# A decoder layer with 16 tiles: expert weights loaded per step, shares carried with the rows, clips and transposes moved, row pairs summed by TensorE

**Trace summary.** One profiled execution on the slowest core, in us unless ns is written; L12 is line 12 of the kernel. 1 busy time (PEld: TensorE's weight loads), 2 busy tenths in 40 slices (PEclk: granted clock), 3 DMA queues, 4 the chain that ended last, 5 costly groups with the idle time before them and its releaser, 6 DMA issues.

```text
span 474.3 us, 11072 instructions
## 1 busy us (share of the span) xinstructions
PE 334.3 (70%) x3287; PEld 260.9 (55%) x3287; DVE 248.0 (52%) x838; ACT 183.9 (39%) x458; POOL 128.8 (27%) x188
## 2 busy tenths in 40 slices
PE   4368197997988988988988987775516999990000
PEld 3356075765766766766765764643305888870000
DVE  5024054574575575575575575444421656563994
ACT  2032245544545545545545554333102555540000
POOL 6001001223223223223223223213210565562231
PEclk9778679999999999999999999879556999996555
DMA  2949825536436436436435534301053555533662
GB/s 89 229 86 290 182 73 100 96 97 131 82 101 129 82 101 136 77 98 135 84 93 133 93 80 86 68 11 35 33 111 90 155 167 159 163 109 122 182 188 73
DMA packets 144527, 53.95 MB, mean 114 GB/s; under 512 B 106896, under 2 KB 141072, under 8 KB 144240
## 3 DMA queue, kind: packets, MB, share of 16 engines
q1 hardware_dynamic: 129760, 37.43, 35.4%
q0 software_dynamic: 3408, 9.33, 5.8%
q10 hardware_dynamic: 11328, 6.82, 4.7%
HBM read 29.66 MB, written 21.78 MB: 108 GB/s over the span
## 4 chain that ended last, share of the span: by engine, by line
PE 33%; DVE 20%; issue 18%; DMA 9%; POOL 8%; SPq 5%; ACT 3%; DVEq 1%; POOLq 1%; ACTq 0%
DMA q_heads<-dqk 5%; PE U L662 4%; PE W L662 4%; PE W L457 3%; PE S L680 3%; PE K L480 3%; DVE ex L942 3%; POOL xs L890 3%; PE U L417 3%; PE K L483 2%; POOL rstd L872 2%; POOL rstdx L872 2%; ACT q_par L770 2%; DVE s_max L951 2%; SPq L311 2%
## 5 line engine op out<-in xcount | busy, mean ns | idle before, releaser
L872 POOL TENSOR_TENSOR rstd<-ve,neg_half 128x1 f32<-128x1 f32 x48 | 28.2, 588 | 174.9 <-DVE ve L978 142.5
L890 POOL DMA_INDIRECT xs<-x_pair,place x32 | 32.2, 1006 | 76.3 <-DVE place L1026 71.4
L922 POOL DMA_INDIRECT yd<-yg,to x39 | 37.4, 959 | 42.6 <-DVE to L1155 41.3
L424 PE MATMUL K<-xT_in,wqkv_sb 128*128 128x128 f32 x256 | 40.0, 304 | 8.4 <-DMA wqkv_sb<-wqkv_dram 6.1
L424 PEld LDWEIGHTS K<-xT_in,wqkv_sb 128*128 128x128 f32 x256 | 35.0, 210 | 14.0 <-issue 11.0
L417 PE MATMUL U<-ex,v 128*17 128x128 f32 x512 | 25.7, 288 | 22.9 <-DVE ex L942 22.9
L437 PE MATMUL Y<-k_blk,q_pairs 128*32 128x128 f32 x512 | 33.5, 414 | 7.8 <-ACT vs L700 7.0
L1031 DVE BATCH_NORM_STATS2 stx<-X 128x6 f32<-128x256 f32 x16 | 6.9, 432 | 59.7 <-PE X L573 59.7
L571 PE MATMUL X<-wo_sb,ctxnT 128*128 128x256 f32 x64 | 20.0, 439 | 17.1 <-ACT ctxnT L700 17.1
L417 PEld LDWEIGHTS U<-ex,v 128*17 128x17 f32 x512 | 9.6, 97 | 39.4 <-issue 30.1
L942 DVE TENSOR_SCALAR ex<-ex,ex_top 128x512 f32<-128x512 f32 x64 | 29.0, 479 | 3.4 <-issue 1.7
(11 more groups left out here) (181 smaller groups left out, 845.0 us busy)
## 6 DMA issues: line engine op xcount, KB each, us to landing
xg<-xs SPq DMA_DIRECT2D x39, 128.5 KB, 2.2
dqk<-qks ACTq DMA_DIRECT2D x16, 256.0 KB, 2.3
yy<-yd SPq DMA_DIRECT2D x16, 256.0 KB, 2.9
xT_in<-xT_dram SPq DMA_DIRECT2D x16, 128.0 KB, 2.1
dv<-vs ACTq DMA_DIRECT2D x16, 128.0 KB, 3.0
x_in<-x_dram SPq DMA_DIRECT2D x16, 128.0 KB, 2.1
ctxT_in<-ctxT_dram SPq DMA_DIRECT2D x16, 128.0 KB
q_heads<-dqk SPq DMA_DIRECT2D x64, 32.0 KB, 2.0
```

The costliest lines, as they stand in the source:

```text
L424: ins = nc.tensor.matmul(K[:, P * m:P * m + P], wqkv_sb[:, c, P * m:P * m + P], xT_in[:, c], start=(c == 0), stop=(c == KC - 1))
L872: return nc.gpsimd.tensor_tensor(o, i, neg_half[:], ALU.pow)
L890: nc.gpsimd.indirect_dma_start(out=xs.rearrange("n p d -> (n p) d"), out_offset=bass.IndirectOffsetOnAxis(ap=place[:, k:k + 1], axis=0), i ...
L922: nc.gpsimd.indirect_dma_start(out=yd.rearrange("n p d -> (n p) d"), out_offset=bass.IndirectOffsetOnAxis(ap=to[b][:], axis=0), in_=yg[b][ ...
```

**Starting point.**

| what | before |
|---|---|
| time, median of 3 runs | 475.29 us (475.0 to 480.08) |
| profiled execution, its own time | 476.17 us |
| its span | 474.3 us |
| TensorE busy | 334.3 us (70%) |
| VectorE busy | 248.0 us (52%) |
| ScalarE busy | 183.9 us (39%) |
| GpSimd busy | 128.8 us (27%) |
| mean granted TensorE clock | 0.874 |
| data moved by DMA | 53.95 MB |

**Task.**

```python
def _L0_attn_ref(x, wq, wk, wv, wo, inv_freq):
    ...
    scores = jnp.einsum('bshd,bstd->bsht', q, k) / jnp.sqrt(jnp.float32(HD))
    weights = jax.nn.softmax(scores, axis=-1)
    attn = jnp.einsum('bsht,bstd->bshd', weights, v)
    attn = attn.reshape(b, s, HIDDEN)
    return attn @ wo.T
...
def _L0_xattn_ref(...):
    scores = jnp.einsum('bhsd,bhtd->bhst', q, k) / scale
    scores = jnp.clip(scores, -50.0, 50.0)
    scores = jnp.where(attend, scores, -10000.0)
    scores = jnp.clip(scores, -50.0, 50.0)
    probs = jax.nn.softmax(scores, axis=-1)
    ctx = jnp.einsum('bhst,bhtd->bhsd', probs, v)
...
def _L0_ffn_ref(x, router_w, gate_proj, up_proj, down_proj):
    scores = jnp.einsum('btd,de->bte', x, router_w).astype(jnp.float32)
    routing_weights, routing_idx = jax.lax.top_k(jax.nn.softmax(scores, axis=-1), K)
    routing_weights = (routing_weights / jnp.sum(routing_weights, axis=-1, keepdims=True)).astype(x.dtype)
    ...
    act = jax.nn.silu(gate) * up
    expert_out = jnp.einsum('btef,efd->bted', act, down_proj)
    return jnp.einsum('bted,bte->btd', expert_out, combine_weights)
...
x = _layernorm(x + _L0_attn_ref(...))
x = _layernorm(x + _L0_xattn_ref(...))
x = _layernorm(x + _L0_ffn_ref(...))
```

**Change tried.** The expert weights and the spare rows are loaded in eight pieces, one expert in each of the steps 2 to 9. The attention weights are issued ahead of step -4, and x_in is issued after the fetches of q_heads and k_blk. Each routed row carries its share (halved) in a new column: exp of the gap on ScalarE, the reciprocal and the product on GpSimd. The slot's result is multiplied by that column as it leaves PSUM, and a buffer of xg is kept until then. The transposes of ctxn and their copy stand ahead of the second query projection and its copies. VectorE's clips of parts 1 and 0 of ex stand between ve2 and x2 of the step before. In the last stage TensorE sums the two rows through the identity into one of four PSUM banks, and VectorE adds x2.

```diff
@@ -36,9 +36,10 @@
 NR = 4
 REGION = B * P // P + 1
 SLOTS = TOP * B + E - 1
-SPARE = E - 1
+SPARE = E
 NB = 6
-DW = D + 1
+NF = 4
+DW = D + 2
 
 
 def decoder_layer(nc, x, xT, ctxT, mask, wqkv, wo, wq2, wk2, wv2, wo2, bq, bk, bv, bo, gamma,
...
+            sp.dma_start(wo_sb[:], wo).then_inc(l_attw, 16)
             for dst, src in ((bq_sb, bq), (bk_sb, bk), (bv_sb, bv), (mask_sb, mask)):
                 sp.dma_start(dst[:], src).then_inc(l_cross, 16)
+            sp.dma_start(x_in[:], x[0]).then_inc(x_loaded, 16)
+            for dst, src in ((wk2_sb, wk2), (wv2_sb, wv2)):
+                sp.dma_start(dst[:], src).then_inc(l_attw, 16)
+            sp.dma_start(ctxT_in[:], ctxT[0]).then_inc(ctxT_loaded, 16)
+            for dst, src in ((wq2_sb, wq2), (wo2_sb, wo2)):
+                sp.dma_start(dst[:], src).then_inc(l_attw, 16)
 
             def step(tP, tO, tQ, tB, tD, tE):
                 if tE is not None:
                     sp.wait_ge(x2_done, tE + 1)
                     sp.dma_start(x2_all[:, bass.ds(tE, 1)].rearrange("p o d -> p (o d)"), x2
                                  ).then_inc(x2_kept, 16)
-                if tB is not None and exists(tB + 1):
-                    sp.wait_ge(r1_done, tB + 1)
-                    sp.dma_start(x_in[:], one(x, tB + 1).rearrange("o p d -> (o p) d")).then_inc(x_loaded, 16)
...
@@ -315,6 +321,9 @@
                     for g in range(NJ):
                         sp.dma_start(k_blk[CW * g:CW * g + HD, g], heads[:, H:2 * H, CW * g:CW * g + CW]
                                      ).then_inc(k_loaded, 16)
+                if tB is not None and exists(tB + 1):
+                    sp.wait_ge(r1_done, tB + 1)
+                    sp.dma_start(x_in[:], one(x, tB + 1).rearrange("o p d -> (o p) d")).then_inc(x_loaded, 16)
                 if tQ is not None:
                     sp.wait_ge(on_done, tQ + 1)
                     sp.dma_start(one(da, tQ).rearrange("o (s p) (h d) -> (o p h) s d", s=NS, d=HD), o_n[:]
...
+            def expert_weights(e):
+                sp.dma_start(wgu_sb[:, :, bass.ds(e, 1)], wgu[:, :, bass.ds(e, 1)]).then_inc(l_experts, 16)
+                sp.dma_start(wd_sb[:, bass.ds(e, 1)], wd[:, bass.ds(e, 1)]).then_inc(l_experts, 16)
+                sp.dma_start(one(xs, E * REGION + e).rearrange("n p d -> p n d"), blank[:, bass.ds(E + e, 1)]
+                             ).then_inc(spare_kept, 16)
+
             step(*tiles(-4))
-            for dst, src in ((wo_sb, wo), (wk2_sb, wk2), (wv2_sb, wv2), (wq2_sb, wq2), (wo2_sb, wo2)):
-                sp.dma_start(dst[:], src).then_inc(l_attw, 16)
-            sp.dma_start(x_in[:], x[0]).then_inc(x_loaded, 16)
-            sp.dma_start(ctxT_in[:], ctxT[0]).then_inc(ctxT_loaded, 16)
             for dst, src in ((bo_sb, bo), (gam_sb, gamma), (bet_sb, beta), (rs_in, rscale)):
                 sp.dma_start(dst[:], src.partition_broadcast(P)).then_inc(l_bias, 16)
             sp.dma_start(rt_sb[:], router).then_inc(l_router, 16)
             sp.wait_ge(c_masks, 2 + NJ)
             sp.wait_ge(c_vones, 1)
             step(*tiles(-3))
-            step(*tiles(-2))
+            for j in range(-2, FIRST):
+                step(*tiles(j))
             sp.wait_ge(c_spare, 1)
-            sp.dma_start(xs[E * REGION:].rearrange("n p d -> p n d"),
-                         blank[:, E:]).then_inc(spare_kept, 16)
-            sp.dma_start(wgu_sb[:], wgu).then_inc(l_experts, 16)
-            sp.dma_start(wd_sb[:], wd).then_inc(l_experts, 16)
-            for j in range(-1, FIRST):
+            with sp.Fori(FIRST, FIRST + E) as j:
+                step(j + 4, j + 3, j + 2, j + 1, j, j - 1)
+                expert_weights(j - FIRST)
+            for j in range(FIRST + E, B + 1):
                 step(*tiles(j))
-            with sp.Fori(FIRST, LAST - 1) as j:
-                step(j + 4, j + 3, j + 2, j + 1, j, j - 1)
-            for j in range(LAST - 1, B + 1):
-                step(*tiles(j))
-
-            sp.wait_ge(n_rest, 1)
+
+            sp.wait_ge(n_step, 1)
             for e in range(0, E, 2):
                 clear_rest(sp, e)
             sp.wait_ge(n_slots, 1)
             sp.wait_ge(rest_kept, 16 * E)
             for k in range(TOP):
                 sp.wait_ge(sorted_x[k], 16 * B)
-            sp.wait_ge(spare_kept, 16)
+            sp.wait_ge(spare_kept, 16 * SPARE)
...
                 if s >= NB:
                     sp.wait_ge(xgT_done, s - NB + 1)
-                    sp.wait_ge(to_done, s - NB + 1)
+                    sp.wait_ge(y_out, s - NB + 1)
                 sp.dma_start(xg[b][:], one(xs, where(s)).rearrange("o p d -> (o p) d")).then_inc(xg_loaded[b], 16)
...
                     if t >= NB:
-                        sp.wait_ge(ln3_step, 5 * (t - NB) + 2)
+                        sp.wait_ge(sum_done, t - NB + 1)
                     sp.dma_start(yy[t % NB][:], pair[t]).then_inc(xg_loaded[t % NB], 16)
...
@@ -537,14 +544,6 @@
                         pe.wait_ge(qk_out, tP)
                     project(0)
                     project(1)
-                if tB is not None:
-                    pe.wait_ge(x1T_out, tB + 1)
-                    pe.wait_ge(r1_done, tB + 1)
-                    for m in range(KC):
-                        for c in range(KC):
-                            ins = nc.tensor.matmul(W[:, P * m:P * m + P], wq2_sb[:, c, P * m:P * m + P],
-                                                   x1T[:, c], start=(c == 0), stop=(c == KC - 1))
-                    ins.then_inc(q2_done, 1)
                 if tD is not None:
                     pe.wait_ge(ctxn_done, tD + 1)
                     if tB is not None:
...
                     for c in range(KC):
                         ins = nc.tensor.transpose(T[:, P * c:P * c + P], ctxn[:, P * c:P * c + P], ident[:])
                     ins.then_inc(ctxnT_done, 1)
+                if tB is not None:
+                    pe.wait_ge(x1T_out, tB + 1)
+                    pe.wait_ge(r1_done, tB + 1)
+                    for m in range(KC):
+                        for c in range(KC):
+                            ins = nc.tensor.matmul(W[:, P * m:P * m + P], wq2_sb[:, c, P * m:P * m + P],
+                                                   x1T[:, c], start=(c == 0), stop=(c == KC - 1))
+                    ins.then_inc(q2_done, 1)
...
+            pe.wait_ge(y_out, SLOTS)
+            for t in range(B):
+                b, n = t % NF, t % NB
+                pe.wait_ge(xg_loaded[n], 16 * (len(range(n, SLOTS, NB)) + t // NB) + 16)
+                if t >= NF:
+                    pe.wait_ge(ln3_step, 4 * (t - NF) + 1)
+                for k in range(TOP):
+                    ins = nc.tensor.matmul(sum_banks[b][:, 0:D], ident[:], yy[n][:, k], start=(k == 0),
+                                           stop=(k == TOP - 1))
+                ins.then_inc(sum_done, 1)
...
+                if tE is not None:
+                    act.wait_ge(gap_done, tE + 1)
+                    if after(tE, 1):
+                        act.wait_ge(w_done, tE)
+                    nc.scalar.activation(second[:], gap[:], ACT.Exp).then_inc(second_done, 1)
                 if tB is not None:
                     act.wait_ge(x1T_done, tB + 1)
                     if after(tB, 1):
                         act.wait_ge(q2_done, tB)
                     copy(flat(x1T[:]), T[:, 0:D]).then_inc(x1T_out, 1)
+                if tD is not None:
+                    act.wait_ge(ctxnT_done, tD + 1)
+                    if after(tD, 1):
+                        act.wait_ge(wo2_done, tD)
+                    copy(flat(ctxnT[:]), T[:, 0:D]).then_inc(ctxnT_out, 1)
...
-                    nc.gpsimd.tensor_tensor(x2_id, x2_id, id_step[:], ALU.add).then_inc(id_done, 1)
+                    nc.gpsimd.tensor_tensor(x2_id, x2_id, id_step[:], ALU.add).then_inc(w_step, 1)
+                    pool.wait_ge(c_ids, 2)
+                    pool.wait_ge(second_done, tE + 1)
+                    nc.gpsimd.tensor_scalar(den[:], second[:], 1.0, 2.0, ALU.add, ALU.mult).then_inc(w_step, 1)
+                    pool.wait_ge(w_step, 3 * tE + 2)
+                    nc.gpsimd.tensor_tensor(x2_pair[:, 0, D + 1:DW], den[:], neg_one[:], ALU.pow).then_inc(w_step, 1)
+                    pool.wait_ge(w_step, 3 * tE + 3)
+                    nc.gpsimd.tensor_tensor(x2_pair[:, 1, D + 1:DW], x2_pair[:, 0, D + 1:DW], second[:], ALU.mult
+                                            ).then_inc(w_done, 1)
                     pool.wait_ge(c_ids, 2)
                     pool.wait_ge(place_done, tE + 1)
                     pool.wait_ge(x2_paired, tE + 1)
-                    pool.wait_ge(id_done, tE + 1)
+                    pool.wait_ge(w_done, tE + 1)
...
@@ -933,30 +962,28 @@
         @block.vector
         def _(dve):
             def step(tP, tO, tQ, tB, tD, tE):
-                def clip(r):
-                    if tD is None:
+                def clip(r, t):
+                    if t is None:
```

(98 more changed lines are left out.)

34 lines of the change are left out of this document (12 added, 22 removed).

**After the run.** Faster: a run takes 5.6% less time than it did.

| what | before | after |
|---|---|---|
| time, median | 477.69 us (4 runs) | 450.68 us (4 runs, 449.16 to 453.3) |
| profiled execution, its own time | 476.17 us | 451.3 us |
| its span | 474.3 us | 449.5 us |
| TensorE busy | 334.3 us | 358.2 us |
| VectorE busy | 248.0 us | 241.1 us |

The ratio is 0.9438, with a 95% interval of 0.935 to 0.9526: the kernel is faster by 5.6%, or 27 us. More runs of the kernel before were made beside those of the change, so its median here is that of four.

What follows compares the result with a forecast made beforehand. The prediction took three places to set the end: the prologue, waits in the loop, and VectorE running without a pause in the last stage. Gains of 10 + 5 + 14 + 7 = 36 us gave 439 us, range 428 to 453.

Steps and rivals of the forecast that it cites:

- The expert load costs the prologue 10 us: Prologue: the expert load queues ahead of tile transfers; loading one expert per loop step removes about 10 us.
- The way to a slower kernel: Loop: expert pieces delay q_heads transfers (13 us), later q_par costs 20 us, for 482 us; chance of slower 0.02.
- Another 5 us from fetching q_heads ahead of r1 and from earlier attention weights: Prologue and drain: fetching q_heads before the wait for r1 and issuing attention weights earlier take another 5 us.
- The clips moved into VectorE's 0.85 us wait bring 1.1 us a step: Loop: two clips moved into the wait start matmuls about 1.1 us earlier; about 13 steps give 14 us.
- The shares' small operations on GpSimd lie in its idle time: Loop: the shares' small operations on GpSimd fall in its idle time; no gain or cost was counted.
- The ctxn order counts zero, since the scores need q_par and q_par comes later: Loop: earlier ctxn transposes remove a 0.78 us wait, but ScalarE writes q_par later, which the scores need; counted zero.
- The slots keep their time: Slots, between loop and last stage: their time was claimed to stay unchanged.
- The last stage loses 7 us: Last stage: TensorE sums the pair; 16 tiles at 0.5 us, less 1 us for the first sum, give 7 us.

**Why the prediction was right in direction and total, and where its steps failed.**

The kernel became faster by 27 us (477.69 to 450.68 us; forecast 439 us, range 428 to 453 us). The main cause is that each steady step fell from 17.62 to 16.06 us because two orders of work were changed, and that the expert load left the prologue. The two orders are those of VectorE's clips and of the transposes and copy of ctxn, the cross-attention's result. With the ctxn order alone put back the kernel took 467.65 us and a step 16.98 us; with the clips alone put back it took 457.9 us and a step 16.68 us; with the expert load alone back in the prologue it took 464.21 us. These three are worth 17.0, 7.2 and 13.5 us of the kernel's time. Two parts of the same change, the later release of the slots' input buffers and the sums on TensorE, gave 18.5 us back behind the steps in the profiled execution, which is why the forecast gain of 36 us was too large.

- **The expert load costs the prologue 10 us: right.** The block kept a fetch of q_heads waiting for 12.66 us; with the block put back alone the first cross-attention norm came 12.0 us later. Loading in pieces was expected to cost something in eight steps, and cost nothing: 16.07 us a step with and without pieces, though the store of q and k took 3.8 us to land in the median instead of 2.3 us. Neither that store nor the fetches behind it were on the path there: from 110 to 260 us the chain of waits holds no transfer among its costly groups. The way to a slower kernel counted on both of its terms, 13 us for these delays and 20 us for a later q_par, and neither came; added to 439 us they give 472 us, and not the 482 us that was stated.
- **Another 5 us from fetching q_heads ahead of r1 and from earlier attention weights: partly wrong.** With x_in's load put back alone the kernel took 453.09 us, not separable from 450.68 us. The first norm came 15.4 us earlier, 3.4 us more than the expert load explains. The earlier attention weights are one source: the first fetch of q_heads, issued behind them before, took 4.45 us and landed at 23.1 us, and now takes 1.91 us and lands at 18.7 us. They were not tried by themselves. The order of ctxn is another, since with it put back alone the first norm came 2.5 us later; the moved clips worked against both, since with them put back it came 2.7 us earlier.
- **The clips moved into VectorE's 0.85 us wait bring 1.1 us a step: right in mechanism, too large in size.** Put back alone they cost 0.62 us a step. With the clips put back and the ctxn order kept, TensorE waited 0.71 us for them and not the 1.14 us of before, which the forecast had taken whole. It also left out that the moved clips hold back a one-time operation of VectorE in the prologue, for which TensorE now waits 1.35 us.
- **The shares' small operations on GpSimd lie in its idle time: nothing speaks against it.** GpSimd's busy time in a step rose from 4.56 to 5.75 us, while the two orders (0.62 and 0.92 us) account for 1.54 of the 1.56 us that the step lost. The operations were not tried by themselves.
- **The ctxn order counts zero, since the scores need q_par and q_par comes later: wrong.** It was worth 0.92 us a step and 17.0 us in all, the largest single part of the gain. The step followed only ScalarE's chain. On TensorE the output projection and its two bias matmuls, 1.3 us, stood between that copy and the scores, so before the change they ran one after another: q_par, ctxnT, projection, scores. Moved ahead, the projection runs while q_par is written.
- **The slots keep their time: wrong, and the largest loss.** They grew from 70.65 to 85.72 us. Each result is multiplied by a column of xg, so a buffer of xg is free only when the result is out; one turn of this ring, with a fetch of 2.3 to 2.4 us in it, takes 5.95 us and carries three slots, 1.98 us each against 1.62 us before. With the share copied out together with the row number and the buffer freed early, the stage took 70.49 us and the kernel 437.81 us.
- **The last stage loses 7 us: wrong in sign.** VectorE's busy time fell by 7.4 us, but the stage grew from 43.1 to 46.5 us, and to between 44.8 and 46.5 us in the five other runs with TensorE's sums. The step took VectorE's busy time for the stage's length and put the sum of two rows by TensorE at 1 us once. The sum takes up to 2.07 us for a tile at the 1.2 GHz clock (1.14 us at 2.4 GHz), which is more than the 0.5 us spared, and it stands in a ring: fetch, sum, addition and norm, store, next fetch. With the pair summed by VectorE again the stage took 43.8 us.

The gains of the steps (26.7 us from the first to the last norm, forecast 14 us) and the losses behind them (18.5 us, forecast a gain of 7 us) partly cancelled. So it is in part luck that the total fell into the range, 2.3 us from its upper end: the forecast put nothing on its largest gain, the order of ctxn (17.0 us), and nothing on its largest loss, the slots (15.1 us).

The page "FP8 and Floating Point Precision" of the Trainium skill, section "TensorE Precision Notes", says that true FP32 takes four passes through the array. An estimate from it and the 1.2 GHz clock: 2 matmuls x 256 columns x 4 passes / 1.2 GHz = 1.71 us. The trace of the changed kernel agrees: where one sum followed the other without a pause it took 1.71 and 1.72 us.

**What to carry to other kernels.**

When a consumer starts to read from a fetched buffer later than before, follow the ring from that read to the fetch that waits for it and back, and count how many items one turn carries; six buffers carried only three slots here, and a copy of two columns in place of one (0.16 against 0.14 us) took 15.2 us off the stage and 12.9 us off the kernel. When work is moved between two engines' orders, follow both engines up to the next common wait: the zero in this forecast came from following one. And before work is moved to an engine, price it in rows of that engine at the clock that it may have there: TensorE, without a matmul for the 6.85 us before, ran its first sums of the last stage at the lower level here.

**What the runs showed of the hardware that was not expected.**

TensorE's granted clock in the last stage was 0.57, so most of its sums ran at the 1.2 GHz level although it was busy for 28.7 of 46.5 us. The chain of waits at the start of that stage shows the price of a float32 pair at that level, isolated and back to back:

```profile
406.01 2.04 PE T L709 x4
408.06 1.71 PE Y L709 x4
409.76 1.72 PE W L709 x4
```

One sum later in the stage, after those, took 1.14 us, at the higher level (a granted clock of 0.89 from 411.6 to 416.0 us). Kernels with the same code in that stage had other clocks: 0.72 with x_in moved back, where it took 46.5 us too, and 0.77 with the share copied, where it took 44.8 us. The clock alone doesn't settle the stage's length. With the share copied, eight sums in a row took 1.13 us, and they started 2.04 us apart on the mean (406.94 to 421.19 us), because TensorE waited for a fetch of yy ahead of each, 0.44 to 1.20 us. That is little less than the 2.11 us a tile of VectorE's weighted sums before: an estimate from the two paces is 16 x 0.07 = 1.1 us for the whole stage at the higher clock. In the changed kernel sums of 2.07 us started 2.37 us apart (420.97 to 437.54 us).

In a steady step with a piece the DMA share was 0.67, against 0.48 in a step of the kernel before, and the step was no longer than one without a piece, while the same bytes in one block held a single small fetch for 14 us. What cost time there was that the fetch stood behind the whole block.
